# The last layer of a four-layer network: top-two experts in tiles of gathered tokens in place of all experts over all tokens

### What is the reference?

```python
logits = xt @ Wr.T + bias                       # xt: layernorm(x), 1024 x 256
probs = softmax(logits)
topk_val, topk_idx = top_k(probs, 2)
w = topk_val / (sum(topk_val, -1, keepdims=True) + 1e-9)
g = einsum('th,ehi->tei', xt, Wg)
u = einsum('th,ehi->tei', xt, Wu)
y = einsum('tei,eih->teh', silu(g) * u, Wd)
oh = one_hot(topk_idx, 16)
routed = einsum('tke,tk,teh->th', oh, w, y)
shared = silu(xt @ sWg) * (xt @ sWu) @ sWd
x = x + routed + shared
```

### Which lines change?

The top two experts of each token are found with compares and reductions. Every expert gets one tile of 128 slots, and 15 more tiles go to the experts that have more than 128 tokens. Each token and rank gets a slot; matmuls of zero-one masks give the place in the expert's list and then, for every slot, the token and rank. The normalised tokens are stored to DRAM; each of the 31 tiles is gathered from there by an indirect DMA, turned on PE, put through its expert, and scattered by an indirect DMA to a row per token and rank. The weights of all experts stay in SBUF; those of the 15 further tiles are loaded by an index read at run time. At the end 16 plain loads bring the rows back, and DVE adds them to `x` with their weights. The diff, cut to its core (of the removed code, nearly all is left out; it stands above):

```diff
+NOVER = T // P - 1
+NMORE = (2 * T + E1 * (P - 1)) // P - E1
+NSLOT = E1 + NMORE
...
+        self.up = m.sb("last_up", [P, 2, NSLOT + 1, KD, I1])
+        self.dn = m.sb("last_dn", [I1, NSLOT + 1, D])
         self.routed = m.sem("last_routed")
...
+        self.shared = m.sem("last_shared")
+        self.fixed = [m.sem(f"last_fixed{i}") for i in range(E1 // 2)]
+        self.more = [m.sem(f"last_more{i}") for i in range(NMORE)]
+    def first_in(self, sp, wr_t, bias, shared):
         sp.dma_start(self.gate[:, :, :], wr_t.rearrange("(k p) e -> p k e", p=P)).then_inc(self.routed, 16)
         sp.dma_start(self.bias[:, :], bias.partition_broadcast(P)).then_inc(self.routed, 16)
...
+    def fixed_in(self, sp, i, wg, wu, wd):
+        e = 2 * i
+        for n, w in enumerate((wg, wu)):
+            sp.dma_start(self.up[:, n, e:e + 2, :, :], w[e:e + 2].rearrange("e (k p) i -> p e k i", p=P)
+                         ).then_inc(self.fixed[i], 16)
+        sp.dma_start(self.dn[:, e:e + 2, :], wd[e:e + 2].rearrange("e i d -> i e d")).then_inc(self.fixed[i], 16)
+    def more_in(self, sp, i, e, wg, wu, wd):
+        for n, w in enumerate((wg, wu)):
+            mine = w.rearrange("e d i -> (e d) i")[bass.ds(e * D, D), :]
+            sp.dma_start(self.up[:, n, E1 + i, :, :], mine.rearrange("(k p) i -> p k i", p=P)).then_inc(self.more[i], 16)
+        mine = wd.rearrange("e i d -> (e i) d")[bass.ds(e * I1, I1), :]
+        sp.dma_start(self.dn[:, E1 + i, :], mine).then_inc(self.more[i], 16)
...
+        pair = [m.ps(f"pair{i}", [P, 2, 512]) for i in range(4)]
+        bank = [pair[i // 2][:, i % 2, :] for i in range(8)]
+        turned = [bank[i].rearrange("p (k n) -> p k n", k=KD) for i in range(4)]
+        sgu = [pair[3], pair[0]]
+        sy = [bank[2 + i].rearrange("p (r d) -> p r d", r=2) for i in range(2)]
+        lg_ps = bank[4][:, 0:TT * E1].rearrange("p (t e) -> p t e", e=E1)
+        inv_ps = bank[4][:, 256:256 + 2 * NSLOT].rearrange("p (a e) -> p a e", a=2)
+        pos_ps = bank[5][:, 0:TT * E1].rearrange("p (t e) -> p t e", e=E1)
+        tot_ps = bank[5][:, 256:256 + E1]
+        xt_ps = [bank[i][:, 0:KD * P] for i in range(2)]
+        gu_ps = [bank[6 + i][:, 0:2 * P].rearrange("p (j n) -> p j n", j=2) for i in range(2)]
+        y_ps = [bank[i][:, 0:D] for i in (2, 3, 5)]
...
+            last.first_in(sp, wr_t, bias, shared)
+            for i in range(E1 // 2):
+                last.fixed_in(sp, i, wg, wu, wd)
+            sp.wait_ge(owner_s, 1)
+            for i in range(NMORE):
+                e = sp.value_load(owner[0:1, i:i + 1], min_val=0, max_val=E1 - 1)
+                last.more_in(sp, i, e, wg, wu, wd)
+            sp.wait_ge(kept, 16 * NSLOT)
+            for n in range(NR):
+                t, r = n // 2, n % 2
+                sp.dma_start(back[n], y_dram[r * T + t * P:r * T + (t + 1) * P, :]).then_inc(came[n], 16)
             for i in range(4):
...
+                sp.wait_ge(x_s, 2 * i + 2)
                 sp.dma_start(out[:, 2 * i:2 * i + 2, :], x[:, 2 * i:2 * i + 2, :]).then_inc(stored, 16)
             sp.wait_ge(stored, 64)
...
+            pool.wait_ge(sent_x, 64)
+            pool.wait_ge(tok_s, 1)
+            for j in range(NSLOT):
+                pool.indirect_dma_start(rows[:, j, :], None, xn_dram,
+                                        bass.IndirectOffsetOnAxis(ap=tok[:, j:j + 1], axis=0)).then_inc(got[j], 16)
+            for j in range(NSLOT):
+                pool.wait_ge(y_c, j + 1)
+                pool.indirect_dma_start(y_dram, bass.IndirectOffsetOnAxis(ap=home[:, j:j + 1], axis=0), rows[:, j, :], None
+                                        ).then_inc(kept, 16)
...
+            def shared_up(c, j):
+                for k in range(KD):
+                    mm = pe.matmul(sgu[c][:, j, :], last.up[:, j, NSLOT, k, :], xn_t[:, k, c * 512:(c + 1) * 512],
+                                   start=(k == 0), stop=(k == KD - 1))
+                if j:
+                    mm.then_inc(sgu_mm, 1)
+            def shared_down(i):
+                pe.wait_ge(sh_s, i // 2 + 1)
+                if i >= 2:
+                    pe.wait_ge(xs_s, i - 1)
+                for r in range(2):
+                    off = (2 * (i % 2) + r) * P
+                    mm = pe.matmul(sy[i % 2][:, r, :], h_sh[:, i // 2, off:off + P], last.dn[:, NSLOT, :],
+                                   start=True, stop=True, skip_group_check=True)
+                mm.then_inc(sy_mm, 1)
+            norm_turn(0)
+            norm_turn(1)
+            logits(0)
+            norm_turn(2)
+            logits(1)
+            pe.wait_ge(last.shared, 48)
+            shared_up(0, 0)
+            norm_turn(3)
+            logits(2)
+            logits(3)
+            shared_up(0, 1)
+            shared_up(1, 0)
+            shared_up(1, 1)
+            pe.wait_ge(chosen_s, 1)
+            pe.matmul(pos_ps[:, :, :], before[:, :], chosen[:, :, :], start=True, stop=False, skip_group_check=True)
+            for t in range(TT - 1):
+                mm = pe.matmul(pos_ps[:, t + 1:TT, :], ones[:, :], chosen[:, t:t + 1, :].broadcast_to([P, TT - 1 - t, E1]),
+                               start=False, stop=(t == TT - 2), skip_group_check=True)
             for t in range(TT):
+                mm = pe.matmul(tot_ps, ones[:, :], chosen[:, t, :], start=(t == 0), stop=(t == TT - 1), skip_group_check=True)
+            mm.then_inc(tot_mm, 1)
+            shared_down(0)
+            shared_down(1)
+            for n in range(NR):
+                pe.wait_ge(hot_s, n // (NR // 2) + 1)
+                mm = pe.matmul(inv_ps.rearrange("c a e -> c (a e)"), hot_c[:, n, :], hot_id[:, n, :, :].rearrange("p a e -> p (a e)"),
+                               start=(n == 0), stop=(n == NR - 1), skip_group_check=True)
+            mm.then_inc(inv_mm, 1)
+            shared_down(2)
+            shared_down(3)
+            def turn(j):
+                pe.wait_ge(got[j], 16)
+                if j >= 2:
+                    pe.wait_ge(xt_c, j - 1)
+                else:
+                    pe.wait_ge(sh_s, 2)
                 for k in range(KD):
...
+                    mm = pe.transpose(xt_ps[j % 2][:, k * P:(k + 1) * P], rows[:, j, k * P:(k + 1) * P], ident[:, :])
+                mm.then_inc(xt_mm, 1)
+            def up(j):
+                if j >= E1:
+                    pe.wait_ge(last.more[j - E1], 48)
+                elif j % 2 == 0:
+                    pe.wait_ge(last.fixed[j // 2], 48)
+                pe.wait_ge(xt_c, j + 1)
+                if j >= 2:
+                    pe.wait_ge(h_s, j - 1)
+                for n in range(2):
+                    for k in range(KD):
+                        mm = pe.matmul(gu_ps[j % 2][:, n, :], last.up[:, n, j, k, :], xt[j % 3][:, k, :],
+                                       start=(k == 0), stop=(k == KD - 1), skip_group_check=True)
+                mm.then_inc(gu_mm, 1)
+            def down(j):
+                pe.wait_ge(h_s, j + 1)
+                if j >= 3:
+                    pe.wait_ge(y_c, j - 2)
+                else:
+                    pe.wait_ge(xs_s, 4)
+                pe.matmul(y_ps[j % 3], h[j % 2][:, :], last.dn[:, j, :], start=True, stop=True, skip_group_check=True
+                          ).then_inc(y_mm, 1)
+            turn(0)
+            turn(1)
+            up(0)
+            for j in range(NSLOT):
+                if j + 2 < NSLOT:
+                    turn(j + 2)
+                if j + 1 < NSLOT:
+                    up(j + 1)
+                down(j)
...
+                act.wait_ge(xn_s, 2 * i + 2)
+                act.dma_start(xn_rows[:, 2 * i:2 * i + 2, :], xn[:, 2 * i:2 * i + 2, :]).then_inc(sent_x, 16)
                 act.wait_ge(turn_mm, i + 1)
...
+                act.copy(xn_t[:, :, 2 * i * P:(2 * i + 2) * P], turned[i]).then_inc(turn_c, 1)
+            act.wait_ge(low_s, 1)
+            act.activation(prob[:, :, :], logit[:, :, :], ACT.Exp).then_inc(exp_s, 1)
+            for c in range(2):
+                act.wait_ge(sgu_mm, c + 1)
+                act.activation(act_s[:, c, :], sgu[c][:, 0, :], ACT.Silu).then_inc(ssilu_s, 1)
+            def silu(j):
+                act.wait_ge(gu_mm, j + 1)
+                if j >= 2:
+                    act.wait_ge(h_s, j - 1)
+                act.activation(act_g[j % 2][:, :], gu_ps[j % 2][:, 0, :], ACT.Silu).then_inc(silu_s, 1)
+            def keep(j):
+                act.wait_ge(y_mm, j + 1)
+                act.copy(rows[:, j, :], y_ps[j % 3]).then_inc(y_c, 1)
+            for j in range(NSLOT):
+                silu(j)
+                if j:
+                    keep(j - 1)
+            keep(NSLOT - 1)
...
+            def leader(r, of):
+                then(dve.tensor_reduce(best[:, r, :], of, AX.X, ALU.max))
+                then(dve.tensor_tensor(equal[:, :, :], of, across(best[:, r, :]), ALU.is_equal))
+                then(dve.tensor_tensor(key[:, :, :], equal[:, :, :], along(after_e), ALU.mult))
```

(186 more changed lines are left out.)

134 lines of the change are left out of this document (56 added, 78 removed).

### What did one profiled run look like?

One profiled execution on the slowest core, in us unless ns is written; L12 is line 12 of the kernel. 1 busy time (PEld: TensorE's weight loads), 2 busy tenths in 40 slices (PEclk: granted clock), 3 DMA queues, 4 the chain that ended last, 5 costly groups with the idle time before them and its releaser, 6 DMA issues. The chain is left out here.

```text
span 1829.9 us, 38644 instructions
## 1 busy us (share of the span) xinstructions
PE 1551.1 (85%) x14453; PEld 1076.4 (59%) x14453; DVE 1169.9 (64%) x2403; ACT 854.3 (47%) x2385; POOL 734.5 (40%) x1054
## 2 busy tenths in 40 slices
PE   5988961588436889999999999999999899859998
PEld 2543340355313667776777777677767667745565
DVE  6884149322555678777877878787787676425444
ACT  3335840222024665666566566656665665311111
POOL 6001000565114265656646665565566366320000
PEclk9999985699767999999999999999999999869999
DMA  7000022273723445456454545555555462220111
GB/s 236 0 2 3 1 84 60 85 212 107 227 47 81 108 131 142 127 136 168 114 155 135 152 122 164 150 128 133 145 157 129 124 165 85 61 64 29 41 35 49
DMA packets 226824, 196.43 MB, mean 107 GB/s; under 512 B 87250, under 2 KB 203858, under 8 KB 224592
## 3 DMA queue, kind: packets, MB, share of 16 engines
q1 hardware_dynamic: 218768, 180.35, 36.0%
q0 software_dynamic: 3456, 9.43, 1.7%
q10 hardware_dynamic: 4416, 4.20, 0.7%
HBM read 121.79 MB, written 72.03 MB: 106 GB/s over the span
## 5 line engine op out<-in xcount | busy, mean ns | idle before, releaser
L1673 PE MATMUL d_big<-all_xn_t,all_w 128*128 128x512 f32 x512 | 264.7, 650 | 27.7 <-DVE d_conv L1891 21.4
L1891 DVE SCALAR_TENSOR_TENSOR d_conv<-d_big,all_cw,d_conv 128x1023 f32<-128x1023 f32 (+2 forms) x192 | 245.4, 1278 | 50.6 <-ACT d_conv L2055 48.1
L2241 POOL TENSOR_TENSOR d_y<-d_y,all_xn 128x256 f32<-128x256 f32 x128 | 96.9, 757 | 183.3 <-DVE d_y L2032 151.5
L1673 PEld LDWEIGHTS d_big<-all_xn_t,all_w 128*128 128x128 f32 x512 | 98.1, 207 | 119.5 <-issue 96.8
L2155 ACT COPY d_ys<-d_big 128x128 f32<-128x128 f32 x256 | 61.0, 266 | 199.3 <-PE d_big L1824 140.3
L1862 PE MATMUL d_big<-all_wo,d_yt 128*128 128x256 f32 x512 | 127.8, 395 | 12.7 <-DVE d_yt L1961 12.7
L1795 PE MATMUL d_big<-all_w,all_xn_t 128*128 128x256 f32 x512 | 124.3, 386 | 0.0
L2405 PE MATMUL e_gu<-all_xn_t,all_last_up 128*128 128x512 f32 x272 | 122.1, 602 | 0.0
L1935 DVE SCALAR_TENSOR_TENSOR d_AI<-d_big,d_b_col,d_decay 128x256 f32<-128x256 f32 x256 | 105.7, 474 | 24.2 <-PE d_big L1686 19.8
L1862 PEld LDWEIGHTS d_big<-all_wo,d_yt 128*128 128x128 f32 x512 | 98.2, 199 | 26.1 <-issue 13.3
L1795 PEld LDWEIGHTS d_big<-all_w,all_xn_t 128*128 128x128 f32 x512 | 93.5, 190 | 18.5 <-issue 7.2
(11 more groups left out here) (377 smaller groups left out, 3709.1 us busy)
## 6 DMA issues: line engine op xcount, KB each, us to landing
turned_kq_scratch<-d_turned SPq DMA_DIRECT2D x32, 512.0 KB
d_kq_tok<-turned_kq_scratch SPq DMA_DIRECT2D x128, 128.0 KB
turned_v_scratch<-d_vs SPq DMA_DIRECT2D x16, 1024.0 KB
d_vs<-turned_v_scratch SPq DMA_DIRECT2D x64, 256.0 KB
grouped_y_scratch<-d_yx SPq DMA_DIRECT2D x32, 512.0 KB
d_yx<-grouped_y_scratch SPq DMA_DIRECT2D x128, 128.0 KB
all_w<-in_L_attn_W_qkvz SPq DMA_DIRECT2D x16, 768.0 KB
l_hold<-in_L_ffn_gate_up_proj SPq DMA_DIRECT2D x48, 192.0 KB
```

Source lines behind the costliest of these rows:

```text
L1673: mm = pe.matmul(big[0][:, c, :], w_sb[par][:, k, n * DK:(n + 1) * DK], xn_t[:, k, c * 512:(c + 1) * 512], start=(k == 0), stop=(k == KD - 1))
L1891: dve.scalar_tensor_tensor(conv[:, sh:T], src[:, 0:T - sh], cw[:, bass.ds(g, 1), COLUMN_OF[j], 3 - sh], conv[:, sh:T], ALU.mult, ALU.add). ...
L2241: pool.tensor_tensor(part, part, zs[:, t, :], ALU.mult).then_inc(s["yg_s"], 1)
```

### What were the times without the change?

| | before |
|---|---|
| median of three runs | 1809.76 us (1809.5 to 1817.97) |
| span of the profiled execution | 1829.9 us |
| PE busy | 1551.1 us (85%) |
| DVE busy | 1169.9 us (64%) |
| ACT busy | 854.3 us (47%) |
| POOL busy | 734.5 us (40%) |
| gate and up matmuls of the last layer (L2405) | 122.1 us of PE |
| down matmuls of the last layer (L2417) | 61.5 us of PE |

### What did the forecast say?

The matrix engine was taken as the last layer's bound, about 183 us. From logits at 1649 us, 24 + 4 + 3 + 71 + 3 and 4 + 10 + 4 end at 1772 of the span, 58 less; predicted 1752 us, range 1734 to 1772.

### Did it help?

Change in run time: -4.1%.

| | before | after |
|---|---|---|
| median time, four executions each | 1810.49 us (1809.5 to 1817.97) | 1738.36 us (1735.99 to 1739.37) |
| ratio after / before, 95% interval | | 0.9589 (0.957 to 0.9609) |
| span of the profiled execution | 1829.9 us | 1737.2 us |
| last layer in it, from its first BATCH_NORM_STATS2 to the end | 1630.9 to 1829.9: 199.0 us | 1606.9 to 1737.2: 130.3 us |
| PE busy | 1551.1 us | 1432.0 us |

A forecast was written before the change was run, and what follows sets the result against it.

The forecast's parts named there:

- What bounds the old layer: In the last layer before the change, the matrix engine works without a gap on 17 dense experts, about 183 us.
- start of the layer to the logits: Last layer's opening: logits ready at 1649 us instead of 1647, as two shared matmul calls go before the last.
- routing, logits to lists: Before the tiles: some 45 small vector steps, two exchanges with the matrix engine and the masks, about 24 us.
- first gather: Ahead of the first tile: 3.0 us to landing for a gather, paid once as 4 us.
- clock, tiles and draining the last: Tile loop: 3 us for the slow clock, 71 us for 31 tiles, 3 us to drain the last.
- scatter behind the last tile: After the tile loop: one scatter on the path, 4 us.
- sixteen loads, issue and landing: Behind the last scatter: sixteen loads of 0.45 us issue each plus landing, 10 us.
- last additions and store: End of the kernel: the last additions and the store, 4 us as before.
- The step that failed: In the tile loop, gathers cost GpSimd 0.97 us each, under a tile's 2.3 us; 4 us paid once.
- The tile: One routed tile: four 0.33 us calls, a 0.45 us down call, two 0.2 us transposes; 2.3 us with waiting.
- The clock: Matrix engine idle during routing: its clock likely falls to 0.50, and the first tiles pay 3 us more.
- The other side: Tile loop without overlap: about 5 us a tile through four engines, 155 us, kernel about 1835 us; slower given 0.02.

### Why was the prediction right in its direction and range, and wrong in its inner terms?

**The outcome.** The kernel went from 1810.49 to 1738.36 us. The main cause is that 16 dense experts left PE: with eight of them left out of the old kernel the last layer was 82.7 us shorter, 10.3 us an expert, so the sixteen held 165 us, all of it on the path. The 31 tiles, with what was added around them, took back some 96 us of that, and the layer fell from 199.0 to 130.3 us.

**What bounds the old layer** was read rightly: PE, without a gap, in 17 dense experts. The forecast put 183 us on the path for them, the sum of busy rows; the chain of the old kernel has 178. With eight experts left out PE was busy for 85.0 us of a stretch of 85, so no hidden cost stands beside it.

**The sum.** The forecast counted 141 us for the new layer (1631 to 1772 us of the span); it took 130.3. Term by term:

| term | forecast, us | measured, us | by |
|---|---|---|---|
| start of the layer to the logits | 18 | 16.2 | 1606.9 to 1623.1 |
| routing, logits to lists | 24 | 17.8 | to 1640.9 |
| first gather | 4 | 4.8 | to 1645.7 |
| clock, tiles and draining the last | 77 | 53.9 | to 1699.6 |
| scatter behind the last tile | 4 | 22.0 | to 1721.6 |
| sixteen loads, issue and landing | 10 | 10.0 | to 1731.6 |
| last additions and store | 4 | 5.6 | to 1737.2 |

The last column has the time at which each term ends in the changed kernel. The last two rest on these pieces of its chain (start us, length us, what):

```profile
1727.70 3.86 DMA all_xn_t<-last_ranked_scratch
...
1732.57 0.49 DVE all_x L2803
```

**The step that failed** is "Gathers cost GpSimd 0.97 us each, under the 2.3 us of a tile", with one scatter, 4 us, behind the last tile. Gathers and the last scatter were so taken as hidden or paid once. A gather alone is cheaper than a tile, but a tile needs a gather and a scatter from the same engine. From start to start a gather takes 1.25 us and a scatter 1.28 us, 2.53 us a tile, above the forecast tile of 2.3 us and far above the real one. The busy time of 0.95 us that a row shows leaves out 0.30 us of issue between two of them. Over 31 tiles POOL was occupied for 78.4 us on end, and 20 us of that lay bare behind the last tile. The old kernel's trace held both terms: its second layer also gathers and scatters on POOL, at 0.97 and 1.01 us, and the view of those gathers has the pause of 0.30 us (us, times):

```profile
  issue: 10.4, 34
```

Four runs show that this is the cause of the bare 20 us. With gathers and scatters in turn, the same number, the last layer stayed at 131.5 us; with the gathers replaced by plain loads from SP (of rows that are not the experts' own) it fell to 110.5 us; with the scatters replaced by plain stores from SP (into rows that are not the tokens') to 109.5 us; with 16 tiles instead of 31 to 91.9 us, 38.4 us less, as 30 indirect DMAs at 1.27 us say, where 15 tiles on PE would be 24 us.

**The tile was sized too long.** The forecast took 0.33 us for a call of 128 columns and 2.3 us for a tile, some waiting included. The 0.33 us is the busy time of eight calls of the old kernel's third layer, 2.6 us. These run two by two (four records), and the busy time of a pair overlaps that of the next instruction (start us, length us, engine and line):

```profile
1590.29 0.61 PE L1842 MATMUL d_big<-d_ys,d_AI 128*128 128x128 f32 x4
1590.73 0.68 PE L1804 MATMUL d_big<-d_S,d_kq 128*128 128x128 f32 x4
```

From start to start the pair takes 0.44 us, so 0.22 us a call. In the changed kernel's steady state the chain shows (start us, length us, what):

```profile
1668.63 0.52 PE e_pair L2600 x2
1669.15 0.22 PE e_pair L2577 x2
1669.37 0.89 PE e_pair L2590 x8
1670.26 0.52 PE e_pair L2600 x2
```

Four calls of 128 columns take 0.89 us, two transposes 0.22, the down call 0.52: 1.63 us a tile and no waiting for other engines. That is 21 us less than forecast for 31 tiles, and the whole term was 23 us too long. This error and the missed 18 us of scatters cancelled for the most part. That the time came out inside the range of 1734 to 1772 us is luck in this sense: with the tail of scatters hidden, as the forecast had it, the kernel would have taken some 1718 us (an estimate, 1738.4 less the 20 us that either half of the indirect DMAs gave back), below the range.

**The routing**, the 17.8 us from the logits to the lists, was over-counted by 6 us: a step of DVE over 128 elements takes 0.32 us from start to start, a small one some 0.2 us, and PE's last part of it 0.6 us. The largest steps were the masks over 128 slots, twice 1.2 us. **The clock** did what the forecast said: 0.50 from 1633 to 1646 us, while DVE made the lists and the first gather was on its way, and 1.00 again from 1650 us, so that it was the first tiles alone that paid. What it cost is not to be told apart from draining the last tile: 53.9 us less 31 times 1.63 leaves 3.4 us for both, where the forecast had 3 and 3. **The other side** of the prediction, tiles that do not overlap at 5 us each, did not happen: 1.63 us a tile.

The Trainium skill, page "DMA: Bandwidth & Descriptors", section "SWDGE vs HWDGE vs iDMA", says that the descriptors of a DMA issued from GpSimd are computed by software on its cores, and those of SP and ACT by hardware. The trace agrees in the price, though it does not show how descriptors are made: 1.25 us from one gather of 128 rows to the next on POOL, 0.47 us from one plain load of 128 rows to the next on SP. The same page, in "Anatomy of one DMA — SWDGE (gpsimd) path", calls the generation of descriptors small and puts most of a DMA's fixed cost into the receipt of the write. For an indirect DMA of 128 rows the measurement differs: of the 2.44 us from the last scatter's issue to its landing POOL itself is busy for 0.97. For 62 in a row it is POOL's 1.25 to 1.28 us each that is paid, and the landing once.

### What carries over to other kernels?

When a dense stage is made sparse, count what every tile asks of each engine, and add up all requests on the engine that has the queue: gather and scatter share one, and 2.53 us of it is more than 1.63 us of matmuls. Take the time from start to start of a back-to-back series, not the busy time of one. When the sum of a queue exceeds that of the engine that feeds it, expect little from another order (the one tried here gave 131.5 us for 130.3); fewer requests on that queue are worth their full time, 38.4 us for 30 of them, until the next bound is reached, here PE after 20 us. Plain DMAs from SP took the load off here, but only by moving other rows; a correct kernel without one half of the indirect DMAs was not built.

### What did the runs show of the hardware?

- An indirect DMA of 128 rows of 1 KB occupies POOL for 0.95 us (gather) or 0.97 us (scatter), and the next begins 0.30 us behind it: 1.25 and 1.28 us in series, 1.27 to 1.31 us when gathers and scatters alternate. It took no longer with the DMA engines 93% busy than with them 29% busy.
- Plain stores of the same tiles from SP took 22.2 us for 31, the last ones waiting for their tiles; the median store occupied SP's queue for 0.45 us.
- At a granted clock of 1.00 a float32 call of 128 columns with its own weights costs 0.22 us when such calls follow one another, and a float32 transpose of 128 by 128, which shows as one record, 0.11 us. Busy rows give 0.27 us for that call (33.3 us for 124), since records overlap.
- From 1633 to 1646 us PE was busy for 5.2 us of 13 at a granted clock of 0.50; in the next 4 us, busy for 3.6, its mean was 0.68, and behind them it was 1.00.
- The layers ahead of the last, the same code in all of these kernels, ended between 1599.4 and 1630.9 us of the profiled executions, and between 1599.4 and 1620.7 without the long one of before. So a difference below 10 us between two such kernels is not to be read from a few total times. The length of the changed stage told more: 131.5 and 130.3 us for the same 62 indirect DMAs in two orders, 110.5 and 109.5 us with one half of them gone.
